# A causal mask added by quarter-array products in the second pass of an attention

## The diff under test

The mask of a diagonal block is made by four products on quarters of the array (64 rows by 64 columns) for two heads, not by two products on the whole array. Head 0 uses rows 0 to 63 of the array, head 1 rows 64 to 127, and each writes the upper and the lower half of its PSUM buffer by one product. A product on rows 0 to 63 needs all its operands on partitions 0 to 63, so a second mask with its halves swapped is made once, at the start.

```diff
@@ constants, vector
         dve.wait_ge(s_fillm, 4)
-
+        dve.tensor_copy(K["mask_x"][0:P // 2, :], K["mask_k"][P // 2:P, :])
+        dve.tensor_copy(K["mask_x"][P // 2:P, :], K["mask_k"][0:P // 2, :])
         dve.wait_ge(s_e, 1)
@@ layer1_heads, pass2
             if diag >= 0:
                 for h in range(2):
                     at = 2 * (STEPS * g + n) + h
+                    rows = slice(ROWS * h, ROWS * h + ROWS)
                     pe.wait_ge(s_exp, at + 1)
-                    pe.matmul(p2_ps[at % BANKS][:, diag:diag + P], ident_b[:], mask_k[:], start=True, stop=False, skip_group_check=True)
+                    for half, masks in enumerate((mask_x, mask_k) if h else (mask_k, mask_x)):
+                        pe.matmul(p2_ps[at % BANKS][half * ROWS:(half + 1) * ROWS, diag:diag + P], ident_b[rows, rows], masks[rows, :],
+                                  start=True, stop=False, skip_group_check=True)
```

More of the change, by code:

```diff
@@ L1548, in layer1_heads @@
 def layer1_heads(nc, st, mem, late, K, qkv_proj, down, fill_ps, p1_ps, p2_ps, sum_ps):
-    ident, ident_r, ident_b, mask_q, mask_k = (K[x] for x in ("ident", "ident_r", "ident_b", "mask_q", "mask_k"))
+    ident, ident_r, ident_b, mask_q, mask_k, mask_x = (K[x] for x in ("ident", "ident_r", "ident_b", "mask_q", "mask_k", "mask_x"))
     qkv, ctx = K["qkv"], K["ctx"]
@@ L2093, in program @@
         K = {"ident": sb("ident", [P, P]), "ident_r": sb("ident_r", [P, P], F32R), "ident_b": sb("ident_b", [P, P], BF16),
-             "mask_q": sb("mask_q", [P, P], BF16), "mask_k": sb("mask_k", [P, P], BF16), "scal": sb("scal", [P, 3, H0]),
+             "mask_q": sb("mask_q", [P, P], BF16), "mask_k": sb("mask_k", [P, P], BF16), "mask_x": sb("mask_x", [P, P], BF16), "scal": sb("scal", [P, 3, H0]),
              "ls_iaw": T["ls_iaw"], "ls_hws": T["ls_hws"],
```

## The computation

```python
q = (x @ Wq.T).reshape(b, s, G, GS, HD)
k = (x @ Wk.T).reshape(b, s, G, HD)
v = (x @ Wv.T).reshape(b, s, G, HD)
scores = jnp.einsum('bqgjd,bkgd->bgjqk', q, k) / np.sqrt(HD)
mask = qpos[:, None] < qpos[None, :]
scores = jnp.where(mask, -jnp.inf, scores)
w = jax.nn.softmax(scores, axis=-1)
ctx = jnp.einsum('bgjqk,bkgd->bqgjd', w, v).reshape(b, s, D)
```

## Baseline

| what | value |
|---|---|
| median of 3 runs | 3260.03 us (3257.33 to 3261.77) |
| profiled execution, its own time | 3268.54 us |
| its span | 3266.6 us |
| mean granted TensorE clock | 0.949 of full |
| TensorE busy | 3084.0 us (94%) |
| VectorE / ScalarE busy | 2132.7 / 1576.3 us |
| whole-array mask products (L1678) | 512, from 1076.7 to 1398.7 us and from 2708.0 to 3018.0 us |
| one of them, median | 229 ns |
| idle of TensorE before them, until an exponential ended, whole run | 52.3 us (heads1a) and 57.6 us (heads1b) |
| the same between 1100 and 1300 us | 7.7 us |

### One profiled run, no edit

The page is one execution under the profiler, slowest core; times in us unless marked ns, Lnnn a source line. Parts: engine busy times, 40 slices in busy tenths (PEclk is TensorE's granted clock), DMA queues, the critical chain, the costliest instruction groups (busy, mean ns, idle before and its releaser), DMA issues. The chain is left out here.

```text
span 3266.6 us, 51263 instructions
## 1 busy us (share of the span) xinstructions
PE 3084.0 (94%) x18400; PEld 2490.4 (76%) x18400; DVE 2132.7 (65%) x5251; ACT 1576.3 (48%) x2551; POOL 76.0 (2%) x156
## 2 busy tenths in 40 slices
PE   6999999999998999989979999999999989998899
PEld 6999999987777444357879999999878764444687
DVE  5777777776665677454547777777767656774535
ACT  4555555553232566632335555555532325666322
POOL 0000000000001011000000000000000010110000
PEclk8999999999999798879989999999999997999899
DMA  1000000012420000032110000000124200000321
GB/s 55 20 20 19 19 19 19 20 49 62 111 82 23 1 1 1 1 102 86 62 33 21 20 19 19 19 19 20 49 62 117 79 20 1 1 1 1 103 68 55
DMA packets 119016, 122.60 MB, mean 38 GB/s; under 512 B 24640, under 2 KB 82752, under 8 KB 118848
## 3 DMA queue, kind: packets, MB, share of 16 engines
q1 hardware_dynamic: 118848, 120.39, 12.4%
HBM read 103.59 MB, written 16.78 MB: 37 GB/s over the span
## 5 line engine op out<-in xcount | busy, mean ns | idle before, releaser
L663 PE MATMUL heads0b_fill<-heads0b_w,xT_hi 128*128 128x384 f32 x1024 | 266.0, 340 | 11.6 <-DVE heads0b_w L937 11.6
L663 PE MATMUL heads0a_fill<-heads0a_w,xT_hi 128*128 128x384 f32 x1024 | 266.5, 341 | 1.0 <-DVE xT_lo L299 1.0
L702 PEld LDWEIGHTS heads0b_agg_ps<-heads0b_vn,heads0b_attn 128*128 128x128 f32 x2048 | 244.9, 193 | 14.8 <-DVE heads0b_attn L980 5.4
L702 PE MATMUL heads0b_agg_ps<-heads0b_vn,heads0b_attn 128*128 128x128 f32 x2048 | 251.1, 277 | 5.2 <-DVE heads0b_attn L980 3.0
L702 PEld LDWEIGHTS heads0a_agg_ps<-heads0a_vn,heads0a_attn 128*128 128x128 f32 x2048 | 243.1, 191 | 16.6 <-DVE heads0a_attn L980 7.3
L702 PE MATMUL heads0a_agg_ps<-heads0a_vn,heads0a_attn 128*128 128x128 f32 x2048 | 249.6, 276 | 6.3 <-DVE heads0a_attn L980 4.0
L980 DVE TENSOR_TENSOR heads0b_attn<-heads0b_aff 128x1024 f32<-128x1024 f32 x128 | 156.7, 1225 | 112.3 <-PE heads0b_agg_ps L702 67.7
L980 DVE TENSOR_TENSOR heads0a_attn<-heads0a_aff 128x1024 f32<-128x1024 f32 x128 | 156.8, 1225 | 111.9 <-PE heads0a_agg_ps L702 68.2
L663 PEld LDWEIGHTS heads0b_fill<-heads0b_w,xT_hi 128*128 128x128 f32 x1024 | 184.7, 190 | 13.4 <-DVE heads0b_w L937 12.1
L663 PEld LDWEIGHTS heads0a_fill<-heads0a_w,xT_hi 128*128 128x128 f32 x1024 | 184.7, 190 | 3.0 <-DVE xT_lo L299 1.2
L663 PE MATMUL heads0b_fill<-heads0b_w,xT_lo 128*128 128x384 f32 x512 | 172.5, 337 | 0.0
(11 more groups left out here) (526 smaller groups left out, 7303.5 us busy)
## 6 DMA issues: line engine op xcount, KB each, us to landing
heads0a_w_raw<-in_Wkv SPq DMA_DIRECT2D x15, 384.0 KB, 4.1
heads0b_w_raw<-in_Wkv SPq DMA_DIRECT2D x15, 384.0 KB, 4.0
gu0a_raw_gu<-in_gu_words SPq DMA_DIRECT2D x11, 512.0 KB, 4.6
gu0b_raw_gu<-in_gu_words SPq DMA_DIRECT2D x11, 512.0 KB, 4.6
out0a_wo_raw<-in_Wo SPq DMA_DIRECT2D x16, 256.0 KB, 4.0
out0b_wo_raw<-in_Wo SPq DMA_DIRECT2D x16, 256.0 KB, 4.3
heads0a_w_raw<-in_Wqg SPq DMA_DIRECT2D x15, 256.0 KB, 3.4
heads0b_w_raw<-in_Wqg SPq DMA_DIRECT2D x15, 256.0 KB, 3.3
```

Of the source, the lines that this page charges most:

```text
L663: mm = pe.matmul(out, xT[x][:, k, j * P:(j + 1) * P], w[y][:, k, :], start=(k == 0 and (x, y) == PAIRS[0]), stop=(k == KD - 1 and (x, y) = ...
L702: mm = pe.matmul(agg_ps[:, t, :], attn[j % 2][:, t * P:(t + 1) * P], vn[e][:, j, :], start=(j == 0 and t % HALF == 0), stop=(j == NT - 1), ...
```

## Forecast, written ahead of the run

The prediction took TensorE to bound the second attention's two stretches. 256 pairs saving 0.07 us gave 17.9 us, less a third left 12 us, hence 3248 us, range 3236 to 3266 us.

## Measured

Change in run time: +1.4%.

The kernel became slower: 3304.90 us (median of 4, 3303.13 to 3318.86) against 3259.06 us (median of 4, one execution more than in the table above), a ratio of 1.0145, with a 95% interval of 1.0126 to 1.0164. The forecast was 3248 us. The profiled execution after took 3303.13 us, with a span of 3301.1 us; before it was 3268.54 us with a span of 3266.6 us. The mean granted clock of the profiled span fell from 0.949 to 0.934. In all that follows, executions over 1.5% above the fastest of their kernel, which also had a lower granted clock, are left out of medians and ratios; only the kernel without mask products had any, 3325.42 and 3327.78 us beside six between 3271.08 and 3297.18 us.

The account below looks back on a forecast made before the run.

Parts of the forecast that it names:

- The overlap itself: In second-attention mask pairs, four quarter products on disjoint parts of the array run together, costing one stream instead of two.
- Its strongest way to the slow side: Second-attention pairs: no overlap or serial loads, each quarter costing 0.07 us; 36 us added, about 3296 us; slower side 0.16.
- 0.07 us saved per pair: In each of 256 second-attention mask pairs, one stream instead of two saves 0.07 us, 17.9 us in all.
- 12 us after deductions: 17.9 us less a third for each stretch's last group, waits for exponentials, and issue of two more loads and products per pair.
- the first paragraph's: In the second attention's two stretches TensorE is the limit, busy 187.88 of 200 us; work removed there should shorten the time.

Follow-up runs that it names:

- the first experiments: Four kernels: before without mask products, before with each mask product twice, after with quarters on rows 0 to 63, after with 64-column quarters: 3283.59, 3251.59, 3282.18, 3316.61 us.

## Afterwards

### Why the prediction was wrong

**The main cause is the granted clock.** In the two stretches of the second attention the changed kernel spent about 257 us at 1.2 GHz, the kernel before about 171 us. To price that, take a turn: TensorE's work from the first score product of one group to that of the next, 16 in the whole run. A turn of the changed kernel took 37.24 us at the full clock and 45.01 us with 24.3 us of it at 1.2 GHz, so one us at the low level costs a third of a us. The 86 us more make 29 us; the stretches grew by 28.5 us in the profiled executions. Over whole runs the mean clock went from 0.954 (median of the 23 executions of before that ran beside the first experiments) to 0.934, which is 300 and 436 us at 1.2 GHz, and a third of the 136 us is 45 us, against a slowdown of 46 us (3259.06 to 3304.90 us). The work itself took as long as before: a full-clock turn was 37.17 us before and 37.24 us after.

The same sum fits six further kernels. The sum column is an estimate: 16 times the change of the full-clock turn, and a third of a us for each us more at 1.2 GHz by the median clock. Both last columns are against the kernel before that ran beside each.

| kernel | full-clock turn, us | TensorE busy in it | median clock | sum, us | measured, us |
|---|---|---|---|---|---|
| before | 37.17 | 93% | 0.954 | | |
| the change | 37.24 | 93% | 0.934 | +47 | +46 |
| no mask products | 35.87 | 87% | 0.9305 | +31 | +25 |
| each whole-array mask product twice | 38.24 | 94% | 0.9645 | -6 | -7 |
| the change, head 1's quarters behind head 0's on the same rows | 37.57 | 94% | 0.9445 | +28 | +23 |
| the change, each quarter with 64 columns in place of 128 | 36.97 | 93% | 0.9265 | +59 | +58 |
| the change, with the whole-array mask products ahead of the quarters | 41.74 | 97% | 0.939 | +112 | +108 |
| the change, each product on 128 rows by 64 columns, head 1's behind head 0's | 37.60 | 94% | 0.949 | +16 | +15 |

**The clock fell because TensorE had less mask work, and had it overlapped.** Two runs show the direction with opposite signs. With all mask products left out, a turn was shorter at full clock (35.87 against 37.17 us) and the kernel slower than before, 3283.59 us. With every whole-array mask product done twice for nothing, a turn was longer (38.24 us) and the kernel a little faster than before, 3251.59 us (ratio 0.9952 to 0.9995), at a clock of 0.9645. With the four quarters kept but head 1's put behind head 0's in place of beside them, the time was 3282.18 us: that gave back 23 of the 46 us, though it made a full-clock turn 0.33 us longer. The Trainium skill, "TensorE: Matmul & The Clock Gate", section "What's actually happening", says that "the default state is throttled, and activity releases the throttle". The runs with less and with more mask work agree with it in direction; but the busy time of the profile isn't that activity, since the clock fell right after 16.90 us at full clock with 15.93 busy.

What in the work the clock follows stays open. With quarters on the same number of cells the clock was 0.934 side by side and 0.9445 in series, and with twice the cells in series 0.949, within the scatter of the runs. Three simpler rivals don't hold. The number of products: doing the whole-array ones twice gives as many as the change has, and the clock rises. Small products: without any mask products the clock is also lower than before. The length of a turn or the busy share: before and after the change both are nearly equal, 37.17 and 37.24 us and 93%, and the clock is 0.954 and 0.934.

**The overlap itself was forecast rightly.** The prediction said that row halves and column halves run together; in 10 of the 16 pairs of a full-clock turn the four quarters start within 0.01 us. Its strongest way to the slow side, each quarter costing as much as a whole product, did not happen, and its 3296 us came near the result by luck, from another cause.

**The term that was mis-sized: 0.07 us saved per pair.** The prediction took a pair, the mask products of both heads up to the first score product, as 0.21 us. It counted the stream of the second mask product as saved and left the rest alone, for 17.9 us in all, 12 us after deductions. The pair went only to 0.18 us: the scores start 0.17 us behind the last quarter where they were 0.14 us behind the second whole product. And behind whole-array transposes a quarter starts 0.09 us later than a whole product did (0.46 against 0.37 us after the transposes' start), in 7 of the 16 pairs of a turn. The sum had no term for that. In a turn, 0.73 us saved between mask products stand against 0.24 and 0.63 us lost at the two borders, so the 12 us forecast as the net gain were about 0.

Why the borders cost this stays open. The Trainium skill, "TensorE: Matmul & The Clock Gate", section "The mechanism", says that a weight load overlaps running products only on other rows. The trace agrees for the quarters behind transposes, whose loads start with their products and not earlier. It doesn't agree for the second whole-array mask product of the kernel before: its load starts at 1252.14 us, 0.05 us ahead of its product, while the first one, on the same rows, is running. So that sentence doesn't tell the two apart.

**The step that failed** is the first paragraph's: what TensorE no longer does in these stretches should shorten the time. It was read from an engine busy 187.88 of 200 us, as if the clock were fixed. The runs showed the opposite sign: with all the mask products taken out the kernel was 25 us slower. The same row of the trace had the warning: a granted clock of 0.92 in that window, and 0.76 in the next one, where TensorE was busy for 106.29 of 120 us. The clock was already falling at times there, and the sum had no term for it. That missing term is 45 of the 46 us.

### What to carry to other kernels

Where the granted clock of a stretch is below 1.00 while TensorE is busy, work on TensorE isn't a cost with a fixed price: taking array work away, or packing it side by side, can lower the clock and lose more than it saves. Measure such a change in two parts: one unit of the work at full clock before and after, and the time at 1.2 GHz. Here the first was 37.17 and 37.24 us, so there was nothing to win, and the second rose by half. When small products are packed beside each other, also count the borders to whole-array work on both sides: here they took back what the packing gained.

### What the runs showed of the hardware that was not expected

- Useless work can speed a kernel up, here by a quarter of a per cent: with each of the 512 whole-array mask products (128x128) done a second time, the time went from 3259.04 to 3251.59 us.
- After the change the granted clock fell to 0.50 (1.2 GHz) right after 16.90 us at full clock with TensorE busy for 15.93 us, and stayed there while it was busy for 22.77 of 23 us. A high busy share of the profile doesn't keep it up.
- A border between array shapes has a price. In the kernel with the whole-array mask products put back ahead of the quarters, a whole-array product, a quarter and the next whole-array product started 0.15 and 0.17 us apart, where two whole products of the kernel before stand 0.07 us apart. A full-clock turn took 41.74 us in place of 37.24 us there; that holds the added products too, and the two weren't separated.
- The loss reaches past the changed code: 6.0 of the 34.5 us of span were lost in stages whose instructions are the same (1077.01 to 1074.94, 1309.51 to 1314.65 and 248.48 to 251.42 us, from the start to the end of the run without the two stretches). Their granted clock went from 0.98, 0.97 and 0.94 to 0.98, 0.96 and 0.93.
